# 64 attention heads in one row: the batch boundaries of a cross-attention kernel folded into the neighbouring heads

## What was changed

The loop and the separate prologues of batches 1 to 3 go: all engines walk one row of heads n = 0 to 64, and only batch 0 has a prologue. At a boundary, head 15 is followed at once by head 0 of the next batch, whose four stages hold the end of head 15 as any head's do. The next batch's inputs are handled in the last two heads (`first_in` is h = 14, `last_in` is h = 15): load, statistics, normalization in place, 8 transposed groups through the two turn banks. Its first four key chunks go through `item_bank` and `new_keys` and are placed by DMA in head 15. Two products and both sums of the key rotation move from VectorE to GpSimd; all of it is in place in `kv_r`. The split of the values waits until the last product of the old batch and is in stage 3 of the new head 0. The residual `x1` is stored and loaded in head 1. To make room, `turned_q` has two parts instead of three, so the third rotary product of every head waits for GpSimd's first sum, and `q_rest` is gone.

```diff
-    step(0, True, False)
-    with eng.Fori(1, B - 1) as b:
-        step(b, False, False)
-    step(B - 1, False, True)
+        self.n, self.b, self.h = n, n // H, n % H
+        self.next_batch = self.b + 1 if self.b + 1 < B and n < B * H else None
+        self.first_in = self.next_batch is not None and self.h == H - 2
+        self.last_in = self.next_batch is not None and self.h == H - 1
+        self.pairs_on = n < B * H and self.h < H - 2
...
 SyncE, place(at)
+                if at.first_in:
+                    sp.wait_ge(exp_done, n * 16)
+                    sp.wait_ge(a_placed, at.made * 32)
+                    sp.wait_ge(b_placed, at.made * 32)
+                    load_tokens(at.next_batch)
+                    load_table()
...
+                if at.h == 1 and at.b > 0:
+                    load_residual(at.b)
...
+                if at.h == 2 and at.b + 1 < B:
+                    sp.wait_ge(kv_lo, at.b + 1)
+                    load_values(at.b + 1)
...
 GpSimd
+            def rope_keys_crossed(at):
+                b = at.next_batch
+                pool.wait_ge(kv_loaded, b * 32 + 32)
+                pool.wait_ge(rotary_in, b * 16 + 16)
+                pool.wait_ge(kr_ready, b * 32)
+                nc.gpsimd.tensor_tensor(two(kv_t[:, :, 0:hc]), two(kv_r[:, :, hc:C]), trig(1, 0, fc), ALU.mult).then_inc(kv_mult, 1)
+                nc.gpsimd.tensor_tensor(two(kv_t[:, :, hc:C]), two(kv_r[:, :, 0:hc]), trig(1, fc, hc), ALU.mult).then_inc(kv_mult, 1)
+            def rope_keys_sums(b):
+                pool.wait_ge(kv_mult, b * 3 + 3)
+                nc.gpsimd.tensor_tensor(kv_r[:, :, 0:hc], kv_r[:, :, 0:hc], kv_t[:, :, 0:hc], ALU.subtract).then_inc(kv_roped, 1)
+                nc.gpsimd.tensor_tensor(kv_r[:, :, hc:C], kv_r[:, :, hc:C], kv_t[:, :, hc:C], ALU.add).then_inc(kv_roped, 1)
             def head(at):
                 n = at.n
+                if at.first_in:
+                    rope_keys_crossed(at)
                 if at.has(1):
                     rotary_low(n + 1)
                 if at.has(-1):
                     pool.wait_ge(wo_hi, n)
                     low(wo[1][:], wo_in[:], wo[0][:]).then_inc(wo_lo, 1)
+                if at.first_in:
+                    rope_keys_sums(at.next_batch)
                 if at.has(1):
                     rope(n + 1, 0)
                     rope(n + 1, 1)
...
 TensorE, head(at); turn_next makes two groups, next_taken waits until VectorE has split one
                 if before:
                     context(n - 1, 1, 1)
+                if at.first_in:
+                    turn_next(nb, 0, n, 0)
                 score(2, 0)
+                if at.first_in:
+                    next_taken(nb, 0)
                 turned(1, 0)
...
                 turned(1, 3)
+                if at.first_in:
+                    turn_next(nb, 2, n, 1)
...
                 turned(2, 3)
+                if at.first_in:
+                    turn_next(nb, 4, n, 2)
                 if here:
+                    if late:
+                        pe.wait_ge(kv_lo, at.b + 1)
+                        context(n, 0, 0)
                     context(n, 0, 1)
...
 ScalarE, head(at)
+                if at.first_in:
+                    norm_root(nb)
                 exps(1)
+                if at.first_in:
+                    inputs_hi(nb, 0)
+                    inputs_hi(nb, 1)
...
+                if at.h == 0 and 0 < n < B * H:
+                    values_hi(at.b)
...
 VectorE, chain_rope
-                    nc.vector.tensor_tensor(turned_q[64:P, m, :], item_bank[0:64, :], sin_q[0:64, m, :], ALU.mult)
+                    dve.wait_ge(rope_sum, n * 3 + 1)
+                    nc.vector.tensor_tensor(turned_q[64:P, 0, :], item_bank[0:64, :], sin_q[0:64, m, :], ALU.mult)
...
 VectorE, head(at), the part of h = 14
+                if at.first_in:
+                    norm_stats(nb)
                 maximum(1, 0)
...
+                if at.first_in:
+                    norm(nb, 0)
+                    norm(nb, 1)
                 if after:
                     chain_rope(n + 1, 0)
+                if at.first_in:
+                    norm(nb, 2)
+                    norm(nb, 3)
+                    inputs_low(nb, 0)
+                    inputs_low(nb, 1)
                 maximum(2, 0)
                 maximum(2, 1)
                 turned(1, 0)
                 if after:
                     chain_rope(n + 1, 1)
+                if at.first_in:
+                    rope_keys_straight(nb)
                 maximum(2, 2)
...
                 shift(2)
+                if at.first_in:
+                    inputs_low(nb, 2)
+                    inputs_low(nb, 3)
```

More of the change, by code:

```diff
@@ L133, in attention @@
     wq = (wq_hi, sb("wq_lo", [P, D], F32R))
-    wr = pair("wr", [P, CQ])
+    wr_hi = sb("wr_hi", [P, CQ], F32R)
+    with ExitStack() as shared:
+        wr_in = over(shared, "wr_in", [P, CQ + QT * R])
+    wr = (wr_hi, sb("wr_lo", [P, CQ], F32R))
+    sb("wc_whole", [P, QT * R])
     wc = sb("wc", [P, QT, 2, R], F32R)
-    wr_in = sb("wr_in", [P, CQ + QT * R])
     wc_in = wr_in[:, CQ:].rearrange("p (m r) -> p m r", r=R)
@@ L146, in attention @@
     with ExitStack() as shared:
+        straight = over(shared, "straight", [P, QT, S])
+    qr = (qr_hi, sb("qr_lo", [P, QT, S], F32R))
+    turned_q = sb("turned_q", [P, 2, S])
+    with ExitStack() as shared:
+        kv_t = over(shared, "kv_t", [P, LT, C])
+    kvT = pair("kvT", [P, LK])
+    fold_in = sb("fold_in", [P, C + D])
+    qc_lo0 = sb("qc0_lo", [P, S], F32R)
+    qc0 = sb("qc0_hi", [P, S], F32R), qc_lo0
+    kv_r = sb("kv_r", [P, LT, C])
+    kvl = pair("kvl", [P, LT, C])
+    with ExitStack() as shared:
+        trig_k = over(shared, "trig_k", [P, 2, LT, C // 2])
         x_next = over(shared, "x_next", [P, ST, D])
@@ L254, in load_keys, with load_tokens @@
[L254 to L261, removed]
+            def load_tokens(b):
+                sp.dma_start(x_next[:], x[b].rearrange("(t p) d -> p t d", p=P)).then_inc(x_in, 16)
@@ L281, in place_keys @@
                 sp.dma_start(b[0:R], low[R:P]).then_inc(b_placed, 16)
[L283 to L315, removed]
-                    sp.wait_ge(o_stored, H * 16)
[L317 to L324, removed]
@@ L331, in _ @@
+            load_residual(0)
+            for n in range(B * H):
+                place(Place(n))
             sp.wait_ge(qc_lo, B * H * 2)
[L332 to L333 removed]
+            for place_of, src, arrived in expert_inputs:
+                sp.dma_start(place_of, src).then_inc(arrived, 16)
         @block.gpsimd
@@ L393, in head @@
                     first_low(n + 2)
[L395 to L406, removed]
+            first_low(0)
+            rotary_low(0)
+            keys_low(0, 0)
+            keys_low(1, 1)
+            first_low(1)
+            rope_low(0, 0)
+            rope_low(0, 1)
+            for n in range(B * H + 1):
+                head(Place(n))
         @block.tensor
@@ L487, in scores, with turn @@
                 nc.tensor.matmul(score_bank[:, c, 0:width], q[1], k, start=False, stop=True).then_inc(scores_ready, 1)
-            def turn(n, h, t, g, added=None):
+            def turn(n, t, g, added=None):
                 if g < 3:
@@ L686, in _ @@
-            pe.wait_ge(ident_ready, 3)
-            batches(pe, batch)
+                    pe.wait_ge(pro_lo, g - 1)
+                turn_inputs(0, g)
+            pe.wait_ge(ident_ready, 3)
+            for g in range(4):
+                first_inputs(g)
+            pe.wait_ge(pro_lo, 4)
+            chain_a(0)
+            first_inputs(4)
+            chain_b(0, 0)
+            first_inputs(5)
+            chain_b(0, 1)
+            first_inputs(6)
+            chain_b(0, 2)
+            pe.wait_ge(pro_lo, 6)
@@ L689, in _ @@
+            keys(0, 0, 0, score_bank[:, 0])
+            keys(0, 0, 1, score_bank[:, 1])
+            pe.wait_ge(pro_lo, 7)
+            keys(0, 0, 2, score_bank[:, 2])
+            first_inputs(7)
+            chain_c(0)
+            pe.wait_ge(pro_lo, 8)
+            keys(0, 0, 3, score_bank[:, 3])
+            pe.wait_ge(kv_lo, 1)
+            for n in range(B * H + 1):
+                head(Place(n))
         @block.scalar
@@ L727, in keys_hi @@
                 act.wait_ge(kr_ready, n * 2 + (i + 5))
-                if not (at.h == 0 and at.fold and i == 0):
+                if n > 0 or i > 0:
                     act.wait_ge(a_placed, at.made * 32 + i * 32)
@@ L882, in _, with values_hi, head, turned @@
-            norm_root(0)
-            batches(act, batch)
+            def values_hi(b):
+                hi(kvl[0][:], kv_r[:]).then_inc(kv_hi, 1)
+            def head(at):
+                n, nb = at.n, at.next_batch
+                here, before, after, later = at.has(0), at.has(-1), at.has(1), at.has(2)
+                def turned(t, g):
+                    if here:
+                        turn_hi(n, t, g)
+                def turned_before(g):
+                    if before:
```

(155 more changed lines are left out.)

506 lines of the change are left out of this document (221 added, 285 removed).

## The computation

```python
def attention(x, kv, Wq, w_kc_q, w_kc_kv, W_qr, W_kr, Wo):   # B=4, S=512, D=512, L=1601, H=16
    q_hk = (layernorm(x) @ Wq.T).reshape(B, S, 16, 128)
    q_big = rope(einsum('bshk,hkq->bshq', q_hk, w_kc_q))     # 384 wide
    kv_r = rope(kv)                                          # [4, 1601, 128], used as keys and as values
    q_r = einsum('bshq,hqr->bhsr', q_big, W_qr)              # 64 wide
    k_r = einsum('bld,hdr->bhlr', kv_r, W_kr)
    attn = softmax(einsum('bhsr,bhlr->bhsl', q_r, k_r))
    ctx_c = einsum('bhsl,bld->bhsd', attn, kv_r)
    ctx = einsum('bhsd,hkd->bhsk', ctx_c, w_kc_kv)
    return heads_joined(ctx) @ Wo.T
x = x + attention(...)
x = x + experts(layernorm(x))      # routed, top 2 of 8; not touched by the change
```

## Baseline

| what | value |
|---|---|
| time, median of 3 (lowest to highest) | 2543.76 us (2543.34 to 2545.79) |
| profiled execution: time, span | 2544.11 us, 2542.4 us |
| PE busy | 2336.1 us (92%) |
| DVE busy | 2063.6 us (81%) |
| ACT busy | 1673.1 us (66%) |
| POOL busy | 884.2 us (35%) |

### One profiled run, no edit

How to read it: one execution, slowest core, us unless ns; L and a number is a source line. 1 busy time by engine, 2 the same in 40 slices (tenths; PEclk the granted TensorE clock), 3 DMA queues, 4 the chain that set the end, 5 groups by cost and what they waited for, 6 DMA issues and landing times. The chain is left out here.

```text
span 2542.4 us, 45643 instructions
## 1 busy us (share of the span) xinstructions
PE 2336.1 (92%) x14504; PEld 2075.1 (82%) x14504; DVE 2063.6 (81%) x4053; ACT 1673.1 (66%) x4305; POOL 884.2 (35%) x803
## 2 busy tenths in 40 slices
PE   4999999996999999987999999969999999867976
PEld 3899999975899999966999999858999999766854
DVE  5888889886888888877888888878888998755445
ACT  3777777764777777746777777747777777552333
POOL 1333333311333333302333333313333333133543
PEclk8999999998999999988999999989999999957988
DMA  3222222212222222122222222212222221354766
GB/s 121 62 63 61 63 64 65 58 62 78 55 55 56 55 55 55 38 77 65 57 60 56 55 55 55 69 45 60 56 55 59 55 57 45 126 219 130 241 202 214
DMA packets 116103, 202.04 MB, mean 79 GB/s; under 512 B 15828, under 2 KB 59224, under 8 KB 113816
## 3 DMA queue, kind: packets, MB, share of 16 engines
q1 hardware_dynamic: 109608, 176.24, 23.3%
q0 software_dynamic: 5680, 18.62, 2.6%
q10 hardware_dynamic: 576, 4.19, 0.4%
HBM read 121.86 MB, written 31.20 MB: 60 GB/s over the span
## 5 line engine op out<-in xcount | busy, mean ns | idle before, releaser
L692 ACT ACTIVATE eT_hi<-turn_bank 128x512 fp32r<-128x512 f32 (+1 forms) x1024 | 492.9, 516 | 463.7 <-PE turn_bank L502 457.5
L1016 DVE TENSOR_REDUCE mx<-score_bank 128x1 f32<-128x402 f32 (+1 forms) x1024 | 562.2, 568 | 111.1 <-PE score_bank L487 106.2
L890 DVE TENSOR_TENSOR eT_lo<-turn_bank,eT_hi 128x512 fp32r<-128x512 f32 (+1 forms) x1024 | 571.1, 584 | 64.3 <-ACT eT_hi L692 56.4
L772 ACT ACTIVATE e<-score_bank,nmax 128x402 f32<-128x402 f32 (+1 forms) x1024 | 593.8, 595 | 18.9 <-DVE nmax L1021 13.7
L502 PE MATMUL turn_bank<-ident,e 128*128 128x128 f32 (+1 forms) x3328 | 484.9, 273 | 13.3 <-DVE eT_lo L890 11.0
L502 PEld LDWEIGHTS turn_bank<-ident,e 128*128 128x128 f32 (+1 forms) x3328 | 397.3, 140 | 52.5 <-DVE eT_lo L890 11.2
L486 PE MATMUL score_bank<-kr,qc_hi 128*128 128x402 f32 (+1 forms) x1024 | 394.9, 386 | 28.9 <-ACT e L772 15.4
L369 POOL TENSOR_TENSOR straight<-straight,turned_q 128x512 f32<-128x512 f32 x180 | 230.8, 1296 | 493.5 <-DVE turned_q L900 480.4
L487 PE MATMUL score_bank<-kr,qc_lo 128*128 128x402 f32 (+1 forms) x1024 | 356.3, 348 | 0.0
L486 PEld LDWEIGHTS score_bank<-kr,qc_hi 128*128 128x128 f32 x1024 | 195.1, 191 | 86.7 <-ACT e L772 56.7
L347 POOL TENSOR_TENSOR qr_lo<-straight,qr_hi 128x512 fp32r<-128x512 f32 x188 | 240.1, 1292 | 22.3 <-ACT qr_hi L692 22.2
(11 more groups left out here) (217 smaller groups left out, 4241.4 us busy)
## 6 DMA issues: line engine op xcount, KB each, us to landing
wr_in<-in_w_first SPq DMA_DIRECT2D x64, 288.0 KB, 3.0
kr<-new_keys_hi SPq DMA_DIRECT2D x168, 100.5 KB, 2.2
kr<-new_keys_lo SPq DMA_DIRECT2D x168, 100.5 KB, 2.2
wq_in<-in_w_first SPq DMA_DIRECT2D x64, 256.0 KB, 2.7
wo_in<-wo_scratch SPq DMA_DIRECT2D x48, 256.0 KB, 2.7
h_scratch<-h SPq DMA_DIRECT2D x39, 256.0 KB, 3.3
early_ew<-in_expert_w SPq DMA_DIRECT2D x8, 1024.0 KB, 11.8
kr<-new_keys_hi SPq DMA_DIRECT2D x56, 99.0 KB, 2.1
```

What stands on the lines that cost most here:

```text
L692: return nc.scalar.activation(out, in_, ACT.Copy)
L772: nc.scalar.activation(e32[:, lo:lo + width], score_bank[:, c, 0:width], ACT.Exp, bias=nmax[:, at.p, t:t + 1], accum_out=sums[:, at.p, t, ...
L890: return nc.vector.tensor_tensor(out, full, f32(high), ALU.subtract)
L1016: nc.vector.tensor_reduce(mx[:, c:c + 1], score_bank[:, c, 0:CHUNKS[c][2]], AX.X, ALU.max).then_inc(max_part, 1)
```

## Forecast, written ahead of the run

TensorE was taken to bound the kernel inside a batch. A boundary's excess of about 46 us was to fall to 20 to 22, a gain of 25, three times 75 us: predicted 2468 us, range 2438 to 2497.

## Measured

Change in run time: -2.3%.

The kernel takes 2487.61 us (median of 4 runs, 2482.66 to 2489.77) against 2543.55 us before (2540.47 to 2545.79): a ratio of 0.9774, 95% interval 0.9762 to 0.9787. That is 56 us less. The profiled execution has a span of 2487.8 us.

What follows compares the result with a forecast made beforehand.

Steps and rivals of the forecast that it cites:

- TensorE as the bound inside a batch: Inside a batch TensorE bounds the kernel, 150.00 of 150 us busy, VectorE close behind at 134.87; a head costs 31.2 us.
- The excess of a boundary before: At each of three batch boundaries the old kernel was put about 46 us over the steady cadence, 138 us in all.
- The batch period of 546.7 us: Period of a batch taken from the trace before; 16 heads at 31.2 us account for 500 of it.
- The excess left after: After the change a boundary was still to cost 20 to 22 us.
- the gain of 25 us a boundary: Saving claimed at each batch boundary, three times, 75 us in all.
- the 29 transposes: Work added to TensorE at a boundary by the change, put at 3 to 4 us.
- Head 14 was to be some 12 us longer: Head 14: about 6 us from VectorE, 2 to 3 from square root and exponential table loads, about 3 from GpSimd's sums.
- Its added VectorE work: Input work on VectorE, 12 to 13 us over three heads with only 3 us each to spare; head 14 takes most.
- the head goes VectorE-bound: Head 14 takes most of VectorE's added work and becomes bound by VectorE, by about 6 us.
- The 3 us forecast for GpSimd's sums: GpSimd's sums stand ahead of the rotary sums that the third exponential follows, adding another 3 us or so.
- Heads 15 and 0 were to wait 3 to 5 us each: Heads 15 and 0 at a boundary wait for shared banks and the value split, 3 to 5 us each.
- The way to the slower side: Third rotary product stalls VectorE over 1 us in all 64 heads, head 14 breaks the pipeline: about 2560 us; slower 0.03.

## Review

### Why the prediction was right, and where its terms were off

**What gave the 56 us.** Before, all engines emptied their pipeline at each of three batch boundaries: from the last full head of a batch to the first of the next, a stretch of 54 us, TensorE was busy 33 us, at a granted clock of 0.78. After the change the first score of the new batch follows the last stage of the old batch's last head without a gap. Measured in the traces from the start of head 14 to the start of the next batch's head 1 (three heads and the boundary), the three boundaries went from 425.0 to 364.4 us. This is the cause of the result. TensorE ran the same work in both, so the 60.7 us divide into idle time, which fell from 82.8 to 42.1 us and is the main cause, and busy time for the same instructions, 342.3 to 322.3 us. About half of these 20 us is the granted clock, an estimate from the busy time at its lower level (half of full), 55.6 us before and 36.5 after; what makes up the other half was not isolated. With the drain alone (the end of the old batch's head 15) put back as a step of its own the kernel took 2506.3 us, 18.7 more, and TensorE idled 18.3 us more at the boundaries, so the drain's overlap is about a third. The other two thirds were not put back one by one; by subtraction they are the next batch's inputs, first queries and keys being made beside running heads, and 2.6 us of them are what the hardware loop cost at the boundaries (read from the kernel before with its loop written out).

**TensorE as the bound inside a batch: right.** It was busy 150.00 of 150 us before and after, and the cadence is 31.2 us a head in the written-out batch and 31.4 in the loop before, 31.2 to 31.3 in batches 1 to 3 after.

**The excess of a boundary before, put at 46 us: right.** The three were 44.6 to 48.2 us over plain heads, 140.5 us together where 138 were forecast. The batch period of 546.7 us that the forecast starts from is not in the rows it stands beside; the trace has 549.7 and 546.2 us between the reciprocals that close two batches' heads 0.

**The excess left after, put at 20 to 22 us a boundary: too small, and this is the step that failed in size.** It was 28.7, 23.3 and 27.8 us, so the gain of 25 us a boundary was 19.0, 24.9 and 16.8. The terms named for it add up to 17 to 22 us, and they are nearly all waits and VectorE's work. TensorE idled 14.6, 13.8 and 13.7 us at the three boundaries. Left out of the sum was TensorE's own busy time, which rose by 14.1, 9.6 and 14.1 us over plain heads: the 29 transposes, which the forecast counted at 3 to 4 us but did not add (they were busy 4.9 us at the second boundary), and a granted clock of 0.91 to 0.96 in eight of the nine heads where a plain head has 1.00, which cost an estimated 7.6, 3.3 and 7.4 us and for which the sum had nothing. Head by head:

- Head 14 was to be some 12 us longer. It was 12.3 us longer at the second boundary and about 14 at the others. Its added VectorE work was sized well (38.56 us busy against 28.08 in a plain head), but the reason given, that the head goes VectorE-bound, was wrong as a sole cause. With statistics and normalization left out VectorE had 5.3 us less to do and head 14 became only 1.1 us shorter on the mean, and 0.5 where the granted clock was the same; with the square root and its two table loads left out it became 1.0 us shorter; with GpSimd's products and sums in another order it became no shorter. None of the three lowered TensorE's idle time over the boundaries by more than 0.2 us (42.1 us; 41.9, 43.6 and 45.1 in these runs); what the first two gained there is nearly all busy time at full instead of half clock (26.4 and 20.0 us at half against 36.5). With all the input work left out it fell to 9.4 us, and head 14 to 30.6 us. The inputs pass from engine to engine between the stages of a head, and when one engine's part is taken away, its time becomes a wait for another. What sets the head's remaining length among these hand-overs was not isolated; leaving out statistics, normalization and root together wasn't tried.
- The 3 us forecast for GpSimd's sums standing ahead of the rotary sums weren't there: 2483.56 us with the order changed can't be told from 2487.61.
- Heads 15 and 0 were to wait 3 to 5 us each, for shared banks and for the value split. The waits were that size: TensorE idled 3.7 us in head 15 and 3.5 in head 0 at every boundary. The heads became longer than that, head 15 by 5.9 to 8.6 us and head 0 by 5.1 to 6.3, the difference being busy time.
- The wait in head 15 was put down to shared banks only. The missed part is the hand-over of the next batch's first keys: four chunks of keys in one head, where an ordinary head makes two, through one staging buffer that a DMA of 2.2 us has to empty. With all input work left out and only these chunks kept, head 15 was still 37.5 us long, 6.2 over a plain head, and TensorE waited 2.43 us at the first hand-over alone. Head 0 took 31.3 us in that run, so its excess is the value split and the other input work.

**Terms outside the boundaries, not forecast.** Start-up became 2.7 us longer in the two profiled executions (0.7 to 3.3 us over the five variants of the changed kernel); what in the new order of the first inputs does it wasn't tried. Writing out the loop of batches 1 and 2 alone made the kernel before 6 us faster (2537.08 us), of which 5.1 lie in plain heads; the changed kernel keeps half of that, because its plain heads take about 0.1 us more than in the written-out kernel before. What costs this 0.1 us wasn't isolated.

**The way to the slower side** was the third rotary product waiting for GpSimd in every head by over 1 us. It didn't happen: all waits of VectorE for GpSimd's rotary sums add up to 0.5 us in the changed kernel, in two places.

**The clock.** It carries the spread between boundaries. At the third, where the three heads took 121.6 us, the granted clock was 0.92, 0.91 and 0.95, and at the second, with 117.1 us, it was 0.96, 1.00 and 0.95. TensorE ran 650 instructions over the three heads at both and idled as long, 13.7 and 13.8 us, but was busy 107.9 us at the third and 103.4 at the second; 14.8 us of the one and 6.6 of the other were at half clock, which gives 4.1 of the 4.5 us. In head 14 of both it had idled three times for 1 to 2.3 us, and in head 0 of the second the clock went to half for 3.4 us as TensorE's wait of 3.5 us for the split values ended. Why it stays at half longer at one boundary than at another was not shown by a run of its own.

**Table loads and key transfers.** In the changed kernel each table load took 1.28 us, the square root's activation starts 0.02 us after its load ends and the exponential's load 0.01 us after that activation, so both switches together took 2.8 us. The Trainium skill, "ScalarE: Activation LUTs", section "What ACT_TABLE_LOAD costs", gives 1283 ns for a load and about 1380 ns for a drain with it, 2.66 us a switch. The trace agrees with the load and shows no such drain. The key transfers go by a hardware queue and took 2.2 us in the median from issue to landing for 100.5 KB. The Trainium skill, "DMA: Bandwidth & Descriptors", section "Anatomy of one DMA — SWDGE (gpsimd) path", gives a fixed cost of about 2.0 us for a transfer on GpSimd's path, another path than this one; the measured time is near it.

### What to carry to other kernels

Where a pipeline of equal steps is emptied at an outer boundary, joining the steps across it can be free (31.3 us for the joined head once its inputs were there) and what is left to pay is the boundary's own work: 63 of the 80 us that remained here. Size that work by its hand-overs and by the main engine's own added time, its granted clock included, and not by the busiest helper's sum: 5.3 us taken from VectorE gave 0.5 to 1.9 us of the head and almost none of TensorE's idle time. And where variants differ by a few us, compare the busy time at either clock level before giving the difference to the edit. Count also the buffers that the boundary's items go through: four chunks through one staging buffer behind a 2.2 us DMA made TensorE wait 3.1 us in a head that became 6.2 us longer.

### What the runs showed that was not expected

- A third of the boundaries' gain, 20.0 of 60.7 us, is not idle time filled but TensorE's same instructions taking less busy time; an estimated 9.6 us of it are the clock.
- The two runs that left out parts of the input work, statistics with normalization and the square root, were 7 and 9 us faster, but in their traces TensorE waited no less at the boundaries. They gained 5.8 and 6.4 us there, and the clock alone is worth an estimated 5.0 and 8.2 us of difference.
- A batch's drain, 17 us long before, was worth only 6.2 us a boundary when overlapped, since TensorE was busy 13.0 of these 17.1 us with work that the joined head has to do as well.
- The hardware loop over batches cost about 0.2 us a head in its plain heads (407.8 against 405.2 us for 13 heads).
- GpSimd took 1.76 to 1.79 us for a key product of 128x832 elements and 1.94 to 1.97 us for a sum of that size; VectorE took 1.01 to 1.03 us for either before. Moving these four operations to GpSimd took 4 us off VectorE; in what order GpSimd does them beside its other work made no difference (2483.56 against 2487.61 us). What putting them back on VectorE would cost wasn't tried.
